# A decoder layer with routed experts: each batch's back half placed beside the next batch's front half, and the first eight expert lists fetched one by one

**Trace summary.** The page is one execution under the profiler, slowest core; times in us unless marked ns, Lnnn a source line. Parts: engine busy times, 40 slices in busy tenths (PEclk is TensorE's granted clock), DMA queues, the critical chain, the costliest instruction groups (busy, mean ns, idle before and its releaser), DMA issues. The chain is left out here.

```text
span 1646.6 us, 29604 instructions
## 1 busy us (share of the span) xinstructions
PE 1193.6 (72%) x8392; PEld 673.7 (41%) x8393; DVE 855.4 (52%) x2452; ACT 550.5 (33%) x1042; POOL 911.4 (55%) x670
## 2 busy tenths in 40 slices
PE   0867376596756877568532029898989999999997
PEld 0433243343333343334322015454555555555554
DVE  3253466936669266692676145444544444444453
ACT  2224044050440504405052024343433434334443
POOL 0167435774357753587344626566565666566664
PEclk9989788798887978779755559999999999999999
DMA  8455415553174621755104667878887788877776
GB/s 253 103 198 193 147 39 135 173 191 131 39 160 163 206 100 39 135 192 192 58 1 58 123 190 154 206 177 188 222 190 185 182 216 176 210 131 142 142 138 93
DMA packets 159148, 245.78 MB, mean 149 GB/s; under 512 B 22208, under 2 KB 99200, under 8 KB 159024
## 3 DMA queue, kind: packets, MB, share of 16 engines
q1 hardware_dynamic: 113616, 152.11, 31.6%
q0 software_dynamic: 41104, 84.24, 26.4%
q10 hardware_dynamic: 4352, 8.45, 1.9%
HBM read 142.54 MB, written 90.24 MB: 141 GB/s over the span
## 5 line engine op out<-in xcount | busy, mean ns | idle before, releaser
L1179 POOL DMA_INDIRECT out<-y,idx_s x160 | 254.2, 1588 | 207.6 <-issue 86.9
L1439 PE MATMUL ps<-wbuf,hT 128*128 (+1 forms) x800 | 217.3, 383 | 0.0
L1416 PE MATMUL ps<-wbuf,xT 128*128 x640 | 211.0, 330 | 0.2 <-issue 0.2
L1417 PE MATMUL ps<-wbuf,xT 128*128 x640 | 211.1, 330 | 0.0
L1418 PE MATMUL ps<-wbuf,xT 128*128 x640 | 210.7, 329 | 0.0
L1165 POOL DMA_INDIRECT xg<-x_rows,idx_g x160 | 157.1, 982 | 67.3 <-issue 30.2
L1331 DVE SCALAR_TENSOR_TENSOR h<-th,ps 128x192 f32<-128x192 f32 x160 | 56.5, 353 | 228.0 <-ACT th L1195 227.7
L1195 ACT ACTIVATE th<-ps 128x192 f32<-128x192 f32 x160 | 52.8, 330 | 313.0 <-PE ps L1418 313.0
L389 POOL DMA_INDIRECT table<-pay,pos x128 | 124.6, 973 | 41.7 <-issue 41.7
L406 POOL TENSOR_TENSOR wst<-fw,wscb 128x1536 f16<-128x1536 f32 x28 | 77.1, 2754 | 117.6 <-DMA split_w<-wst 77.5
L1327 DVE COPY xT<-ps 128x1024 f16<-128x1024 f16 x160 | 109.2, 682 | 12.5 <-PE ps L1394 11.9
(11 more groups left out here) (251 smaller groups left out, 2523.8 us busy)
## 6 DMA issues: line engine op xcount, KB each, us to landing
wbuf<-split_w SPq DMA_DIRECT2D x224, 160.0 KB
split_w<-wst SPq DMA_DIRECT2D x28, 768.0 KB, 5.7
split_w<-wst SPq DMA_DIRECT2D x28, 512.0 KB, 4.1
fw<-w SPq DMA_DIRECT2D x28, 384.0 KB, 3.5
fw<-v SPq DMA_DIRECT2D x28, 384.0 KB, 4.6
act<-w SPq DMA_DIRECT2D x28, 256.0 KB, 3.6
act<-w SPq DMA_DIRECT2D x56, 128.0 KB, 3.8
xa<-x_in SPq DMA_DIRECT2D x4, 1024.0 KB, 9.5
```

The costliest lines, as they stand in the source:

```text
L1179: nc.gpsimd.indirect_dma_start(out, bass.IndirectOffsetOnAxis(ap=idx_s[:, r:r + 1], axis=0), y[:, r, :], None, compute_op=ALU.add).then_in ...
L1416: nc.tensor.matmul(o, hi, w_hi, start=(k == 0), stop=False)
L1417: nc.tensor.matmul(o, hi, w_lo, start=False, stop=False)
L1439: m = nc.tensor.matmul(ps[:, Y + p, :], l, r, start=(n == 0), stop=(n == 4))
```

**Timings so far.**

| what | value |
|---|---|
| time, median of 3 runs | 1652.28 us (1643.49 to 1663.32) |
| the profiled execution's own time | 1648.46 us |
| its span | 1646.6 us |
| mean granted TensorE clock | 0.876 |
| PE (TensorE) busy | 1193.6 us, 72% |
| DVE (VectorE) busy | 855.4 us, 52% |
| POOL (GpSimd) busy | 911.4 us, 55% |
| ACT (ScalarE) busy | 550.5 us, 33% |
| PE busy tenths in 40 slices | 0867376596756877568532029898989999999997 |
| PE clock in tenths, 40 slices | 9989788798887978779755559999999999999999 |

**Task.**

```
x = x + attention(layernorm(x))                 # 16 heads of 32, causal, distance bias, 4 dense projections
x = x + xattn(layernorm(x), fside, ctx)         # per batch: two int8-rounded linears with silu between them
x = x + moe(layernorm(x))                       # 32 experts of hidden size 192, 8 chosen per token
...
def _smooth_quant_linear(x, w):
    s = sqrt(max|x| by column / max|w| by column)
    x_q, w_q = round((x / s) / x_scale), round((w * s) / w_scale)    # scales from row maxima
    return x_q @ w_q.T * x_scale * w_scale.T
...
def _moe(x, wg, w1, v1, w2):
    weights, idx = top_k(softmax(x @ wg.T), 8)
    out = sum over the chosen experts of weight * ((silu(x @ w1) * (x @ v1)) @ w2)
```

**Patch.** Buffers that two stages shared are separated (`x` is dropped, `x1` takes its place; the weight split has buffers of its own), so that one loop stage can hold the back of batch b (rounded linears, last layer norm, routing) and the front of batch b+1 (projections, attention, output projection). The rounded linears keep to banks 6 and 7 of PSUM, the attention to banks 0 to 5, and a pair of heads is exponentiated in five pieces of one bank instead of two pieces of three banks. The rounded first half of each expert weight moves from GpSimd to ScalarE, 8 experts per stage, so no expert is left for the second part. There, the lists of the first eight tiles are fetched singly by ScalarE, each after the choices of one more rank have been scattered (expert t can hold only ranks up to t), and the list of all tiles follows after the seventh tile.

The core of the diff:

```diff
-EB = 7
-LATE = E - B * EB
+EB = 8
+SOON = 8
+UNITS = 5
...
+            def stage(b, back, more):        # TensorE; the other engines have the same
+                n = b + 1
+                if back:
+                    pe.wait_ge(r_read.sem, r_read.at(b, 0))
+                    column_maxima(b, range(6))
+                    column_maxima(b, range(6, 8))
+                if more:
+                    columns(n)
...
+                if more:
+                    projected(n, (2, 3, 4))
+                if back:
+                    turned(b, 0, 1)
+                    weight_steps(b, 0)
...
+                if more:
+                    score_maxima(n, range(4))
+                    maxima_rows(n, 0)
+                    score_maxima(n, range(4, 8))
+                if back:
+                    linear(b, 1, (0, 1))
+                if more:
...
+                    scores(n, 0, range(4))
...
+                    scores(n, 5, range(UNITS))
+                if back:
+                    final_columns(b, (0, 1))
...
+                if back:
+                    logits(b)
+                if more:
+                    values(n, 7)
+                if back:
+                    ranks(b)
+                if more:
+                    attention_out(n)
+            stage(-1, False, True)
+            with pe.Fori(0, B - 1) as b:
+                stage(b, True, True)
+            stage(B - 1, True, False)
...
+            def weights_hi(n, j):            # ScalarE
+                act_e.wait_ge(ew13_ld.sem, ew13_ld.at(n, 2 * j + 2))
+                act_e.wait_ge(ew13_st.sem, ew13_st.at(n, j))
+                nc.scalar.copy(wst13[:, :, 0, :], w13f[:, :, :]).then_inc(ew_hi.sem, 1)
...
-            for n in range(LATE):            # expert part, ScalarE
-                q = n % 2
-                act_e.wait_ge(late_ld[q], 80 * (n // 2 + 1))
-                nc.scalar.copy(late13[n][:, :, 0, :], ...).then_inc(late_hi, 1)
...
+            def load_list(t):
+                block_t = act_e.value_load(block_no[0:1, t:t + 1], min_val=0, max_val=E * BLOCKS - 1)
+                act_e.wait_ge(s_scat[t], 16 * NT)
+                act_e.dma_start(soon[:, t, :], table[bass.ds(block_t * P, P), :]).then_inc(s_soon[t], 16)
...
             for r in range(WAITING):
+                if r + 3 < SOON:
+                    load_list(r + 3)
                 step(r, r, first=r < 2, before=r > 0)
...
+            scatter_choices(0)               # expert part, GpSimd
+            for k in range(1, TOPK):
+                scatter_choices(k)
+                gather(k - 1)
```

More of the change, by code:

```diff
@@ L235, in dense_part @@
[L235 to L237 removed]
+        s_const = sig("s_const", 1, 16)
+        s_wld = [sig(f"s_wld{n}", 1, 16) for n in range(5)]
+        s_whi, s_wlo = sig("s_whi"), sig("s_wlo")
@@ L281, in _ @@
                 sp.wait_ge(s_wlo.sem, n - 1)
-                sp.dma_start((x, x1)[n % 2][:, :, :], weights[n]).then_inc(s_wld[n].sem, 16)
+                sp.dma_start((x1, xn)[n % 2][:, :, :], weights[n]).then_inc(s_wld[n].sem, 16)
             sp.dma_start(fw[:, :, 0:E], wg.rearrange("(k p) n -> p k n", p=P)).then_inc(s_wld[4].sem, 16)
[L284 to L300, removed]
             def load13(e):
@@ L340, in _, with attention_operands @@
-            sp.dma_start(x[:, :, :], x_dram[0]).then_inc(x_ld.sem, 16)
-            attention_operands(0)
-            with sp.Fori(0, B - 1) as b:
-                batch(b, True)
-            batch(B - 1, False)
+            def attention_operands(n, which):
+                dst, hi_rows, lo_row = ((qop, (0, 32), 64), (kop, (0, 64), 32))[which]
+                sp.wait_ge(qk_hi_ok.sem, qk_hi_ok.at(n, 4 * which + 4))
+                for r in hi_rows:
+                    for i in range(HG):
+                        sp.dma_start(dst[r:r + HD, i::HG, :], qk_hi[HD * i:HD * i + HD, 4 * which:4 * which + 4, :]).then_inc(op_ld.sem, 16)
+                sp.wait_ge(qk_lo_ok.sem, qk_lo_ok.at(n, 4 * which + 4))
+                for i in range(HG):
+                    sp.dma_start(dst[lo_row:lo_row + HD, i::HG, :], qk_lo[HD * i:HD * i + HD, 4 * which:4 * which + 4, :]).then_inc(op_ld.sem, 16)
@@ L345, in _ @@
+            stage(-1, False)
+            with sp.Fori(0, B - 2) as b:
+                stage(b, True)
+            stage(B - 2, True, last=True)
             sp.wait_ge(ew13_st.sem, ew13_st.at(B, 0))
@@ L423, in batch, with biased @@
                 nc.gpsimd.tensor_tensor(x3[:, :, D:2 * D], xn[:, :, :], x3[:, :, 0:D], ALU.subtract).then_inc(x3_lo.sem, 1)
+            def biased(n):
+                pool.wait_ge(x1_ld.sem, x1_ld.at(n, 1))
+                for t in range(NT):
+                    nc.gpsimd.tensor_tensor(x1[:, t, :], x1[:, t, :], b_o[:, :], ALU.add).then_inc(xbo_ok.sem, 1)
+            def stage(b, back, more):
+                n = b + 1
+                if back:
+                    root(b, 0)
+                if more:
+                    root_a(n)
+                    weights_lo(n, 0)
+                if back:
+                    smooth(b, 0)
+                    scatter_choices(b, 0)
+                if more:
+                    weights_lo(n, 1)
+                if back:
+                    scatter_choices(b, 1)
+                if more:
+                    weights_lo(n, 2)
+                if back:
+                    smooth(b, 1)
+                if more:
+                    weights_lo(n, 3)
+                if back:
+                    scatter_choices(b, 2)
+                if more:
+                    weights_lo(n, 4)
+                if back:
+                    scatter_choices(b, 3)
+                if more:
+                    weights_lo(n, 5)
+                    weights_lo(n, 6)
+                if back:
+                    root(b, 1)
+                    x3_rest(b)
+                if more:
+                    weights_lo(n, 7)
+                    if not back:
+                        pool.wait_ge(bo_ok.sem, 1)
+                    biased(n)
@@ L655, in link, with residual, linked @@
+            def residual(n):
+                dve.wait_ge(xbo_ok.sem, xbo_ok.at(n, 4))
+                for t in range(NT):
+                    dve.wait_ge(wo_mm.sem, wo_mm.at(n, t + 1))
+                    nc.vector.tensor_tensor(x1[:, t, :], bank[t], x1[:, t, :], ALU.add).then_inc(x1_ok.sem, 1)
+            def linked(b, first):
+                step = [first]
                 def link(i):
@@ L718, in route_rest, with stage @@
                 nc.vector.tensor_scalar(tokf[:, :], tokf[:, :], float(S), None, ALU.add).then_inc(r_tok.sem, 1)
+            def stage(b, back, more):
+                n = b + 1
+                if back:
+                    dve.wait_ge(x1_ok.sem, x1_ok.at(b, 4))
+                    moments(b, 0)
+                if back and more:
+                    moments_a(n)
+                if back:
+                    column_maxima(b, range(6))
+                    dve.wait_ge(x3_lo.sem, x3_lo.at(b, 0))
+                    normed(b, 0)
+                if more:
+                    if back:
+                        normed_a(n)
+                    columns_lo(n)
+                if back:
+                    column_maxima(b, range(6, 10))
+                    smoothing(b, 0)
+                    scaled_rows(b, 0, 1)
+                if more:
+                    projected(n, (0, 1))
+                if back:
+                    scaled_rows(b, 0, 0)
+                if more:
+                    projected(n, (2,))
+                if back:
+                    clip(b, 0, 1)
+                    weight_steps(b, 0)
+                if more:
+                    projected(n, (3,))
+                if back:
+                    clip(b, 0, 0)
+                    weight_steps_out(b, 0)
+                    for t in range(NT):
+                        linear_out(b, 0, t)
+                    activated(b)
+                    column_maxima(b, (10, 11))
+                    smoothing(b, 1)
+                if more:
+                    projected(n, (8,))
+                if back:
+                    scaled_rows(b, 1, 1)
+                if more:
+                    projected(n, (9,))
+                if back:
+                    scaled_rows(b, 1, 0)
+                if more:
+                    projected(n, (10,))
+                if back:
+                    clip(b, 1, 1)
+                    weight_steps(b, 1)
+                if more:
+                    projected(n, (11,))
+                if back:
+                    clip(b, 1, 0)
+                if more and not back:
+                    dve.wait_ge(bo_mm.sem, 1)
+                    nc.vector.tensor_tensor(b_o[:, :], b_o[:, :], bank[6], ALU.add).then_inc(bo_ok.sem, 1)
+                if more:
+                    row_maxima(n, range(4))
+                if back:
+                    weight_steps_out(b, 1)
+                if more:
+                    row_maxima(n, range(4, 8))
+                if back:
```

(237 more changed lines are left out.)

1148 lines of the change are left out of this document (550 added, 598 removed).

**After the run.** The changed kernel takes 1761.83 us (median of four runs, 1754.96 to 1766.56) against 1647.88 us for the kernel before (four runs, 1633.51 to 1663.32). The kernel is slower, by some 114 us. The profiled execution took 1766.56 us, its span is 1764.7 us (before 1646.6) and its mean TensorE clock 0.852 (before 0.876).

What follows compares the result with a forecast made beforehand. Handoffs, not any engine, were taken to bound the dense part, and TensorE the remaining tiles. From 1652 us, 126 for three mixed stages and 24 at the experts' start came off: 1502, predicted as 1500 us, range 1435 to 1570.

Steps and rivals of the forecast that it cites:

- has room: Mixed stages, ScalarE: at least 12 us of weight rounding added to 66 us per batch was expected to fit.
- the strongest way to the other side: ScalarE waits in order for split loads and stores, 8 us per expert: stage some 230 us, total about 1690; slower 0.06.
- 165 us per mixed stage: 208.9 less the two waits, 42.5: Dense part: removing VectorE's waits for the attention's end and a GpSimd root saves about 126 us over three stages.
- net about -24 us: Start of the experts: first tile after about 36 us instead of 76.6, first eight tiles at 6.3 us instead of 4.13.
- The terms that I left at zero: First front and last back: the prediction said they still run alone and gave them no change in time.

**Why the prediction was wrong.**

I predicted 1500 us; it became 1762 us.

**The main cause is a wait that I left out of a price.** The change lays the back half of one batch beside the front half of the next in a mixed stage, and moves the first rounding of the expert weights, eight experts per stage, from GpSimd to ScalarE. I priced it by its busy time, at least 8 x 1.47 = 12 us per stage on an engine that was busy for 66 us of the 209 us of a batch, and said that it "has room". The copying itself came to some 20 us, as each expert has a second copy of 1.04 us. But the cost was elsewhere: each copy may start only when the store of the expert before has read the staging tile and the next load has landed. ScalarE works in order, so it stands there, 62 us per stage by the trace, and behind it stand the tanh, the rows of maxima and the exponentials that the rest waits for. Run with the same copies, loads and stores but a fixed tile in place of the staging tile as their source, so that ScalarE has nothing to wait for (the expert weights are then not the real ones), the kernel took 1665 us instead of 1762: ratio 1.004 instead of 1.072 to the kernel before, 209.3 us per mixed stage instead of 242.4. That is the whole of the measured loss. With the copies put back on GpSimd, waits and all, it took 1712 us. There a root that VectorE needs stands behind them, but VectorE's own instructions also took longer, and no run separates the two.

I had named this mechanism as the strongest way to the other side, with waits of 64 us per stage, a stage of 230 us and 1690 us in all, and gave slower a chance of 0.06. The mechanism was right, and so was the length of the waits (62 us); the chance was much too small. That its 230 us come near the measured 242.4 is partly luck: it adds the whole wait to a stage of 165 us, while the waits cost 33 us on top of a stage of 209.3. The profile before had a sign of it. GpSimd, which did these copies then, waited 117.6 us over the dense part in front of the larger one alone, most of it (77.5 us) for the very stores:

```profile
L406 POOL TENSOR_TENSOR wst<-fw,wscb 128x1536 f16<-128x1536 f32 x28 | 77.1, 2754 | 117.6 <-DMA split_w<-wst 77.5 <-DMA fw<-v 33.8 <-DMA x_rows<-wst 6.3
```

A job that waits on one engine takes its waits along to the next.

**The second failed step is "165 us per mixed stage: 208.9 less the two waits, 42.5".** The two were VectorE's wait for the end of an attention that runs alone, some 29 us per batch, and its wait for a root from GpSimd, 13.5 us. Both did go from where they were: the waits of VectorE for the denominator fell from 117.3 us in four to one of 39.2 us in the first batch's front half, which still runs alone, and the 40.5 us for the root vanished. (208.9 less 42.5 is 166.4; and of the four waits for the denominator the first, 37.5 us, lay in that first front half; the three later ones were 26.6 us each on average, not 29.) The stage did not shrink, not even with ScalarE's waits taken away (209.3 us). Idle time of VectorE is not the length of the path: other waits took its place.

The largest of them, read in the trace alone, is at the same spot. With ScalarE's waits taken away, VectorE waits 19.6 us per stage for the first halves of the last layer norm, because TensorE and ScalarE come to them only behind the sixth pair of heads. So the layer norm, logits and routing that I laid into the old wait are themselves held up there. One other is shown by a run. The change puts v ahead of k, so TensorE waits 8.4 us per stage for the k operands before the score maxima; with k first, and ScalarE free of its waits, a stage took 200.4 us and the kernel 1625 us, 0.985 of the kernel before. The rest of what keeps 200 from 165 was only read in the trace too, in one stage of each kernel: with the waits taken away, VectorE has the root for the first linear's smoothing 28 us after the attention's residual instead of 15, and waits 9.2 us instead of 2.9 for the first output of the first linear. Some 6 of those 13 us are work of VectorE that now lies in between (the next batch's layer norm and two column maxima); the linears also have only two banks of PSUM. No run took these alone, so how the 35 us divide stays open.

**The third step, "net about -24 us" at the start of the experts, had the right sign and the wrong source.** From the end of the last routing to the end the change saves 7.9 us. The output of the first tile is indeed there 38 us earlier (49.7 us after the expert part starts, before 87.4), near the 40 that I had put in, but by the eighth tile 11 us are left. The term that was too small is the pace of these tiles: with their lists fetched one by one I took 6.3 us, for four scatters and a gather, and it was 7.7, against 3.9 before. The second and third tile do come 6.7 and 6.9 us apart; most of the loss is two holes, of 12.7 us where TensorE waited 6.5 us for one gather, and of 16.8 us at the change to the list of all tiles. With all lists fetched together, the eighth tile was out at the same 103.7 us. So the single lists bought nothing; what is kept I put down to the four late experts, which are no longer split there; no run took them alone.

**The terms that I left at zero** were two: the stretch to the first batch's denominator grew by 18.5 us, 12.8 of them again ScalarE's waits (152.0 us without them), and the last batch's back half, which runs alone, by 7.0 us, which stayed when the waits were taken away (136.1 us against 128.2).

**What to carry to other kernels.**

When work moves to another engine, move its waits in the estimate as well: read from the trace what the old engine waited for in front of it, and lay that time in front of whatever follows it on the new engine, which works in order. The wait need not keep its length. For these stores it was 2.8 us per expert on GpSimd (77.5 us for 28) and 7.8 us on ScalarE (187.2 us for the 24 of the mixed stages). A copy through one staging buffer, held up by the store of the copy before, belongs on an engine with nothing urgent behind it, or needs a second buffer; neither was tried here. And a wait that a change removes is worth its length only if no other handoff ends just after: ask, for each removed wait, what would end last instead, and whether the work that is to fill it can start in it.

**What the runs showed of the hardware.**

VectorE's time for the same work depended on what GpSimd did. In three mixed stages it was busy for 421.8 us with GpSimd making the copies, and for 360.4 to 366.6 us with ScalarE making them. In the kernel before, one instruction shows it, once with GpSimd in the weight split and once with GpSimd idle. First GpSimd, then VectorE in the first batch, and then VectorE in the last batch:

```profile
292.89 2.79 POOL L406 TENSOR_TENSOR wst<-fw,wscb 128x1536 f16<-128x1536 f32 x1 [2.08 <-DMA x_rows<-wst]
```
```profile
292.78 0.29 DVE L687 TENSOR_TENSOR gate<-gate,r 128x128 f32<-128x128 f32 x1
292.99 0.28 DVE L690 TENSOR_TENSOR slot<-ps,base 128x128 f32<-128x128 f32 x1
293.30 2.52 DVE L692 TENSOR_TENSOR slot<-slot,counts 128x128 f32<-128x128 f32 x1
...
893.55 0.28 DVE L690 TENSOR_TENSOR slot<-ps,base 128x128 f32<-128x128 f32 x1
893.87 0.29 DVE L692 TENSOR_TENSOR slot<-slot,counts 128x128 f32<-128x128 f32 x1
```

The sum of two SBUF tiles takes 2.52 us instead of 0.29: it starts inside GpSimd's instruction (292.89 to 295.68) and ends 0.14 us after it. The instruction before it, one of whose inputs is in PSUM, runs inside the same GpSimd instruction in its usual 0.28 us. How much of the 61 us between the busy times is of this kind was not counted. The Trainium skill, page "SBUF — State Buffer", section "Who interferes with whom", states that a VectorE instruction with two SBUF inputs contends with a GpSimd instruction that reads SBUF, and that the order of issue decides which of the two is blocked. The trace agrees, by the 2.52 us against 0.29 us in these rows: GpSimd's instruction had started 0.41 us earlier.
